# A two-layer gated cross-attention kernel: the order of products and loads in its prologue

**Profile.** The page is one execution under the profiler, slowest core; times in us unless marked ns, Lnnn a source line. Parts: engine busy times, 40 slices in busy tenths (PEclk is TensorE's granted clock), DMA queues, the critical chain, the costliest instruction groups (busy, mean ns, idle before and its releaser), DMA issues.

```text
span 644.9 us, 11793 instructions
## 1 busy us (share of the span) xinstructions
PE 551.6 (86%) x4378; PEld 318.8 (49%) x4378; DVE 442.5 (69%) x1000; ACT 312.6 (48%) x638; POOL 203.6 (32%) x232
## 2 busy tenths in 40 slices
PE   3769999999988849998797999999999998879453
PEld 1426566666657735777543434444444433336332
DVE  4877867876773674656485878777788877643465
ACT  2435777667668424431354455554646364432032
POOL 1300000000000422433103466665747476645100
PEclk9889999999999958999697999999999999989765
DMA  4431423564566242143100101020100000000000
GB/s 135 108 94 23 125 77 102 135 150 136 137 178 174 87 117 50 47 97 69 56 4 1 49 12 49 13 61 1 61 2 12 1 13 1 1 1 1 0 0 15
DMA packets 40480, 38.62 MB, mean 60 GB/s; under 512 B 16768, under 2 KB 32488, under 8 KB 40424
## 3 DMA queue, kind: packets, MB, share of 16 engines
q1 hardware_dynamic: 40424, 37.87, 22.2%
HBM read 26.42 MB, written 0.23 MB: 41 GB/s over the span
## 4 chain that ended last, share of the span: by engine, by line
PE 64%; DVE 22%; issue 6%; ACT 4%; POOL 2%; DVEq 0%; ACTq 0%; POOLq 0%
PE bank L1406 10%; PE bank L1339 9%; DVE mxc L713 7%; PE bank L1394 6%; PE bank L1328 5%; PE bank L1376 5%; PE bank L1543 4%; PE bank L1561 4%; PE bank L1371 4%; PE bank L1378 4%; DVE rsum L756 3%; ACT P L1161 2%; PE bank L1321 2%; PE bank L1603 2%; DVE rsum L743 2%
## 5 line engine op out<-in xcount | busy, mean ns | idle before, releaser
L713 DVE TENSOR_REDUCE mxc<-bank 128x1 f32<-128x500 f32 x336 | 212.1, 667 | 85.4 <-PE bank L1339 82.9
L1161 ACT ACTIVATE P<-bank 125x448 f32<-125x448 f32 x240 | 122.4, 546 | 53.8 <-PE bank L1378 31.8
L391 POOL TENSOR_TENSOR partial<-w,partial 125x448 f32<-125x448 f32 x64 | 73.0, 1155 | 30.2 <-DVE partial L391 22.3
L391 POOL TENSOR_TENSOR partial<-P,partial 125x448 f32<-125x448 f32 x56 | 66.2, 1188 | 51.6 <-DVE partial L391 25.6
L1376 PE MATMUL bank<-QS,KS 128*128 128x448 bf16 x192 | 69.4, 362 | 2.2 <-ACT QB L1142 0.9
L609 POOL TENSOR_TENSOR MB<-mx,mmask 128x224 bf16<-128x224 f32 x16 | 9.0, 561 | 195.4 <-DVE mx L719 195.4
L1371 PE MATMUL bank<-QS,KS 128*128 128x224 bf16 x384 | 66.1, 263 | 3.3 <-ACT P L1161 1.4
L1378 PE MATMUL bank<-QB,KS 128*128 128x448 bf16 x192 | 68.8, 358 | 0.0
L1161 ACT ACTIVATE w<-bank 125x448 f32<-125x448 f32 x96 | 50.4, 551 | 37.9 <-PE bank L1378 36.3
L1339 PE MATMUL bank<-KS,QS 128*128 128x500 bf16 x168 | 62.7, 383 | 6.1 <-DVE mxc L713 5.6
L1371 PEld LDWEIGHTS bank<-QS,KS 128*128 128x128 bf16 x384 | 32.6, 99 | 26.2 <-ACT P L1161 8.2
(11 more groups left out here) (212 smaller groups left out, 916.9 us busy)
## 6 DMA issues: line engine op xcount, KB each, us to landing
xT<-in_ctxT SPq DMA_DIRECT2D x16, 750.0 KB, 4.3
KS<-halves SPq DMA_DIRECT2D x48, 93.8 KB, 2.2
KS<-partial SPq DMA_DIRECT2D x32, 93.8 KB, 2.2
ctxN<-in_ctx SPq DMA_DIRECT2D x4, 750.0 KB
QS<-in_ctx SPq DMA_DIRECT2D x4, 750.0 KB
w<-in_L_ffn_w SPq DMA_DIRECT2D x2, 1024.0 KB
KS<-O SPq DMA_DIRECT2D x16, 93.8 KB, 2.2
KS<-KS SPq DMA_DIRECT2D x8, 187.5 KB, 2.6
```

The costliest lines, as they stand in the source:

```text
L391: unit.tensor_tensor(SP[:, half, :], a, other, ALU.add).then_inc(A[f"sum{half}"], 1)
L713: nc.vector.tensor_reduce(mxc[:, rt * NCH + j:rt * NCH + j + 1], bank[(c + par) % 2][:, 0:CH], AX.X, ALU.max)\
L1161: nc.scalar.activation(probabilities(L, k), score_bank[k % RING_S][0:KT, 0:HALF], ACT.Exp, scale=scale)\
```

**Old kernel.**

- median of 3 executions: 647.8 us (646.68 to 648.95)
- the profiled execution: 646.68 us, span 644.9 us
- TensorE matmul busy: 551.6 us (86%)
- VectorE busy: 442.5 us (69%)
- ScalarE busy: 312.6 us (48%)
- GpSimd busy: 203.6 us (32%)
- first product of the scores of batch 0: starts at 41.52 us

**Task.**

```python
def _L0_xattn_ref(query, key, value, Wq, bq, Wk, bk, Wv, bv, Wo, bo):   # 16 heads of 8
    q = _split_heads(query @ Wq.T + bq)
    k = _split_heads(key @ Wk.T + bk)
    v = _split_heads(value @ Wv.T + bv)
    scores = jnp.einsum('bhqd,bhkd->bhqk', q, k) / math.sqrt(D_K)
    attn = jax.nn.softmax(scores, axis=-1)
    ...
x = x + jnp.tanh(g_xattn[0]) * _L0_xattn_ref(_layernorm(x, axis=-1), ctx_1024, ctx_1024, ...)
x = x + jnp.tanh(g_ffn[0]) * _L0_ffn_ref(_layernorm(x, axis=-1), ...)      # 8 experts, top 2
x = x + jnp.tanh(g_xattn[1]) * _L1_xattn_ref(_layernorm(x, axis=-1), ctx_1024, ...)
x = x + jnp.tanh(g_ffn[1]) * _L1_ffn_ref(_layernorm(x, axis=-1), ...)      # ternary weights
```

**Change tried.** The key weights, the key bias and the context of batch 0 are loaded ahead of the query weights. TensorE multiplies the three key chunks of batch 0 at three places: before the token transpose, after it, and after the first query group; the values of batch 0 follow the query products, ahead of the maxima, instead of standing between them. ScalarE takes the high key parts at matching places. VectorE takes low key parts 0 and 1 ahead of the query groups and part 2 after the first, and stacks query group 3 after the first three maxima instead of ahead of them. The key chunks of batch 1 stand after maxima 10, 13 and 16 instead of 11, 14 and 17.

```diff
@@ sync @@
             load(ident[:], t["c_ident"], x_in, "x_in")
+            load(wkT[:], t["wkT"], k_in, "k_in")
+            load(bk0[:], t["L0_xattn_bk"].rearrange("(p o) -> p o", o=1), k_in, "k_in")
+            def fetch(b):
+                sp.dma_start(xT[:, b % 2], t["ctxT"][b]).then_inc(A0[f"ctx_in{b % 2}"], 16)
+            fetch(0)
             for r in range(3):
                 load(wq0[:, :, r, :], ...)
                 load(bq0[32 * r:32 * r + 32, :], ...)
             load(qmask[:], t["c_qmask"], w_in, "w_in")
-            load(wkT[:], t["wkT"], k_in, "k_in")
-            load(bk0[:], t["L0_xattn_bk"].rearrange("(p o) -> p o", o=1), k_in, "k_in")
-            def fetch(b):
-                sp.dma_start(xT[:, b % 2], t["ctxT"][b]).then_inc(A0[f"ctx_in{b % 2}"], 16)
-            fetch(0)
             load(wvT[:], t["wvT"], v_in, "v_in")
@@ vector @@
-            v.wait_ge(w_in, counts["w_in"])
-            for g in range(4):
+            def stack_queries(g):
                 v.wait_ge(E["q0_hi"], g + 1)
                 ...
                 signal(last, "q0_stacked")
-            for c in range(NCH):
+            v.wait_ge(k_in, counts["k_in"])
+            for c in range(2):
                 item(A0, L0, "K", c, K0_BANK[c], 0, 0)
+            v.wait_ge(w_in, counts["w_in"])
+            stack_queries(0)
+            item(A0, L0, "K", 2, K0_BANK[2], 0, 0)
+            stack_queries(1)
+            stack_queries(2)
             for c in range(L0.nmax):
+                if c == NCH:
+                    stack_queries(3)
                 item(A0, L0, "M", c, None, 0, 0)
@@ scalar @@
+            a.wait_ge(k_in, counts["k_in"])
+            item(A0, L0, "K", 0, K0_BANK[0], 0, 0)
             a.wait_ge(E["tok_tr"], 1)
             done(nc.scalar.copy(zT[:], bank[2][:, 0:TOK]), "zT_ready")
+            item(A0, L0, "K", 1, K0_BANK[1], 0, 0)
             ...
                 done(nc.scalar.activation(q0(g), ...), "q0_hi")
-                if g >= 1:
+                if g == 0:
+                    item(A0, L0, "K", 2, K0_BANK[2], 0, 0)
+                else:
                     mask(g - 1)
             mask(3)
-            a.wait_ge(k_in, counts["k_in"])
-            for c in range(NCH):
-                item(A0, L0, "K", c, K0_BANK[c], 0, 0)
             for c in range(NCH):
                 item(A0, L0, "V", c, V0_BANK[c], 0, 0)
@@ tensor @@
             pe.wait_ge(x_in, counts["x_in"])
+            pe.wait_ge(k_in, counts["k_in"])
+            item(A0, L0, "K", 0, K0_BANK[0], None, 0, 0)
             pe.wait_ge(E["z_ready"], 1)
             done(tokens_transposed(z, bank[2]), "tok_tr")
+            item(A0, L0, "K", 1, K0_BANK[1], None, 0, 0)
             ...
             for g in range(4):
                 done(nc.tensor.matmul(q0_bank[g][:, 0:TOK], ..., zT[:], start=True, stop=True), "q0_proj")
-            pe.wait_ge(k_in, counts["k_in"])
-            for c in range(NCH):
-                item(A0, L0, "K", c, K0_BANK[c], None, 0, 0)
+                if g == 0:
+                    item(A0, L0, "K", 2, K0_BANK[2], None, 0, 0)
+            pe.wait_ge(v_in, counts["v_in"])
+            for k in range(NCH):
+                item(A0, L0, "V", k, V0_BANK[k], ("K", k, 0), 0, 0)
             pe.wait_ge(E["q0_lo"], 2)
             for c in range(L0.nmax):
                 ...
                 item(A0, L0, "M", c, None, None, 0, 0)
-                if c in (4, 6, 8):
-                    k = (c - 4) // 2
-                    if k == 0:
-                        pe.wait_ge(v_in, counts["v_in"])
-                    item(A0, L0, "V", k, V0_BANK[k], ("K", k, 0), 0, 0)
-                elif c in (11, 14, 17):
-                    k = (c - 11) // 3
+                if c in (10, 13, 16):
+                    k = (c - 10) // 3
                     pe.wait_ge(E["q0_lo"], 4)
                     item(A0, L0, "K", k, K1_BANK[k], None, 1, 1)
```

**Effect.** Run time stayed within half a per cent, up by 0.29%.

| | before | changed |
|---|---|---|
| median of 14 executions | 647.75 us (646.33 to 648.95) | 649.08 us (647.11 to 651.03) |
| the profiled execution | 646.68 us, span 644.9 us | 647.11 us, span 645.3 us |
| first reduction of the maxima starts | 22.91 us | 19.43 us |
| last of the 21 maxima is folded (DVE mx L719) | 38.89 us | 38.97 us |
| first score product | 41.52 us | 41.61 us |

The changed kernel is 0.29% slower: ratio 1.0029, 95% interval 1.0017 to 1.0041. The profiled execution of the changed kernel happens to be the fastest of its 14; a slower one is shown with the third experiment.

The account below looks back on a forecast made before the run. TensorE was taken to become the limit before the first score product; 0.9 us from an earlier first reduction plus 0.2 us among the maxima gave about 1.1 us, so 646.6 us, 8 times in 10 between 644.2 and 648.8.

Parts of the forecast that it names:

- the term for the stacking that the change puts among the maxima: Among the maxima: one query group's low part and stacking, 0.68 + 0.83 us, come in as 1.5 us of VectorE work.
- The start of the maxima: Before the first score product: the first reduction starts near 22.0 us instead of 22.9, 0.9 us gained.
- the case that the prediction named, with 3 us of gain: Among the query products: if TensorE's clock rises already near 12 us, the gain is 3 us.
- The value products: After the query products, which end near 18.1 us: values take 4.0 us at most and end near 21.5.
- TensorE was to be the limit: Ahead of the maxima: with VectorE work moved away, TensorE becomes the limit; the first reduction starts near 22.0 us.
- TensorE's lower clock level: Among the query products: a key chunk costs about 1.7 us at the lower clock level, 0.9 at the fast rate.
- The waits among the maxima: Of VectorE's 2.9 us of waiting for TensorE among the maxima, about 1.7 belong to the values and go.
- The rival named for a slower kernel: At the start: query weights land behind the 750 KB context, query products start 2 to 3 us late; 650 us; slower 0.09.
- Carried to the end unchanged: From the maxima to the kernel's end: the gain of about 1.1 us stays as it is.

Follow-up runs that it names:

- the third experiment: The changed kernel run once more with nothing changed, for a second trace; 649.86 us, ratio 1.0038 to the kernel before.

**Why the prediction was wrong.**

The prediction was 646.6 us, 1.1 us faster, by an earlier start of the maxima; the kernel came out 1.3 us slower, at 649.08 us, above the stated range of 644.2 to 648.8.

**The main cause.** The change starts the first maximum product 2.4 us earlier, and that product is what GpSimd's constant fills wait for. They now run from 19.14 to 25.5 us (they fill parts of the tiles KS and values, and a tile of ones), and the stacking of the fourth query group, which the change puts among the maxima, falls into them. One VectorE instruction that multiplies bf16 by a mask within SBUF did not end until the fill had ended: 2.56 instead of 0.33 us, and the three of the group took 3.63 instead of 0.83, a stall of 2.8 us. With the fills alone moved behind the stacking, the changed kernel took 645.66 us, against 649.86 with nothing moved on the same chip; with that stacking alone moved behind the fills it took 645.09 us. These are the two repairs. The fills moved into the stacking of the kernel before made it 6.0 us slower, 653.22 against 647.26 us. So it is shown from both sides.

**The step that failed** was the term for the stacking that the change puts among the maxima, "1.5 us of stacking come in": 0.68 us for the low part and 0.83 for the three stacking instructions, taken from rows in which no fill ran beside them. It measured 0.68 + 3.63 = 4.3 us in the first trace of the changed kernel (647.11 us), and 4.7 in a second trace of it, of a slower execution (651.33 us). The prediction looked at what each moved instruction waits for on VectorE, ScalarE, TensorE and the DMA queues, and not at what GpSimd does in the new place, though the trace of before shows the fills at 21.56 us, released by the first maximum product:

```profile
21.56 5.29 POOL L558 MEMSET KS<- 96x32 bf16 x2 [13.07 <-PE bank L1339]
```

**The start of the maxima** was right in direction and too small: forecast near 22.0 us, measured 19.43. TensorE was to reach its fast rate at 15 to 16 us; in the first trace it did near 12 us, the case that the prediction named, with 3 us of gain, and in the slower trace near 15.3 us, as forecast. There the start was 20.62 us, still 2.3 earlier than before. The value products took 2.8 us, where at most 4.0 were allowed; by that term they would have ended at 22.1 us (18.1 + 4.0), not at the 21.5 that the forecast went on with. TensorE was to be the limit at this point. In the first trace it was not: VectorE went from stacking the third group straight to the first reduction; in the slower one it waited 0.34 us for TensorE. The forecast called the slow rate TensorE's lower clock level. The passes show the rate (0.76 us per 448 columns, then 0.45 per 500), but the granted clock of the kernel before reads 1.00 from 10 to 24 us, so no row shows that the clock was the reason.

**The waits among the maxima** were to shrink by 1.7 us, as the value products left. Those waits did go, but new ones came: TensorE kept VectorE waiting 2.0 instead of 2.9 us in the first trace and 3.1 in the slower one. TensorE's granted clock was 0.51 and 0.57 from 24.5 to 31.5 us, against 0.78 before. That is no effect of the stall alone: with the fills moved behind the stacking it was 0.51 as well, after TensorE had idled 1.90 us through an undisturbed stacking. The stall is 2.8 to 3.2 us of the 4.2 to 4.8 us that the two repairs gave back; where the rest comes from is open.

**The rival named for a slower kernel**, query weights landing late behind the context, did not occur: in the first trace the first query product waited 0.30 us, for the transposed tokens, and in the slower one it did not wait.

**Carried to the end unchanged** holds only up to the first layer's last maxima, those of batch 7. There the shift against the kernel before was still what it had been at the end of the first maxima, within 0.4 us: 2.9 us later after 2.5 in the slower trace, 1.7 earlier after 1.9 with the fills moved, 3.6 earlier after 4.0 with the stacking moved. Behind that the spans moved by a further 1.7 us up, 1.6 down and 1.0 up, which stays open.

So the reordering is worth 1.6 to 2.2 us by the medians with either repair (ratios 0.9978, 0.9957 to 0.9998, and 0.9956, 0.9938 to 0.9974); as it stands the kernel loses all of that to the collision and is 1.3 us slower than before, and 2.6 on the chip of the repairs.

**What to carry to other kernels.**

When work starts earlier, list what else waits for the same event on every engine, GpSimd's housekeeping too, and lay its new time window over the instructions that were moved. Here a VectorE scaling of bf16 within SBUF was held to the end of a long GpSimd fill, while reductions and a low part that read PSUM kept their time beside it; other instructions were not tried. In a trace such a stall is no idle time and has no releaser: compare the longest with the median instruction of one line and shape.

**What the runs showed of the hardware.**

- In the three traces in which a stacking instruction met GpSimd's two fills of KS, the fills kept their length (5.29 to 5.31 us in all six traces), while the VectorE instruction grew from 0.33 to 2.56, 2.91 or 5.26 us, according to how much of them was left: each ended 0.12 or 0.13 us after their end.
- TensorE's granted clock fell to 0.5 both with the stall, where TensorE had no product for 4.71 us, and without it, where it had none for 1.90 us: the mean from 24.5 to 31.5 us was 0.51 in either case. In the kernel before it was 0.78, after 1.70 us without one. What the low clock costs was not isolated.
- The first instruction of ScalarE's program, the copy of the transposed tokens before, became the high part of a key chunk, and the load of ScalarE's table moved from 0.72 us, where ScalarE had nothing else to do, to 9.56 us, between the first key product and the copy of the transposed tokens, which started at 11.43 instead of 10.89 us (first the kernel before, then the changed one):

```profile
0.72 1.28 ACT L1183 ACT_TABLE_LOAD   x1 [0.72 <-PEq L1699]
```

```profile
9.56 1.28 ACT L1137 ACT_TABLE_LOAD   x1 [9.56 <-PE bank L1332]
...
10.85 0.68 ACT L1137 ACTIVATE halves<-bank,bk 128x500 bf16<-128x500 f32 x1
11.43 0.53 ACT L1194 COPY zT<-bank 128x448 f32<-128x448 f32 x1
```

TensorE had a key chunk to do meanwhile and waited 0.30 us for the copy.
